# A graph layer of 16 graphs: attention mixes the normalised features before the weight product, and the score sums move to VectorE

### Which function is being tuned?

```
h  = relu(layernorm(x))                    # h0 in the kernel
hw = h @ W                                 # h in the kernel before
s1, s2 = hw @ a1, hw @ a2
e  = leaky_relu(s1[:, :, None] + s2[:, None, :], 0.2) * adj
att = softmax(e, axis=2)
x  = x + elu(att @ hw + beta * hw)
h  = relu(layernorm(x))                    # g in the kernel
q, k, v = h @ Wq.T, h @ Wk.T, h @ Wv.T
rel = adj.T * (q @ k.T);  rel = rel / norm(rel, axis=2)
x  = x + rel @ v
```

### Which lines change?

The order of the two products of the first layer is swapped: instead of h = h0 W and y = att h, the kernel makes mix = (att h0) transposed, from h0 as it lies and the transposed attention (24 matmuls of 512 columns), splits mix, and multiplies it by W (24 matmuls of 256 columns). h0 is no longer transposed, and the h product goes. s1 and s2 are now sums along rows on VectorE: eight multiply-and-sum passes per graph over 128x256 (`project`). ScalarE splits off h0's hi half, GpSimd makes its lo half, ScalarE copies s2's row to SBUF. The softmax is now done for graph `later` (one graph further ahead), the transposes of the attention stand around the t product of the step before, and the statistics of x move to the start of VectorE's step. Only one PSUM bank is left for the scores z. The first graphs' share of this runs ahead of the step loop and inside the first step.

```diff
 # VectorE
+            def project(half, b):
+                wait(dve, z_done[NT - 1], b.before)
+                dve.wait_ge(Wa_turned, 1)
+                dve.wait_ge(h0_done[half], b.now)
+                for t in (2 * half, 2 * half + 1):
+                    for k in range(2):
+                        ins = dve.tensor_tensor_reduce(h0_Wa[:, k, t, :], Wa_rows[:, k, :], h0[:, t, :], 1.0, 0.0, ALU.mult, ALU.add,
+                                                       s_sb[:, t, k:k + 1])
+            def lower_mix(c, b):
+                dve.wait_ge(mix_hi_done[c], b.now)
+                dve.tensor_tensor(mix_lo[:, c, :], ps_C[:, c, :], mix_hi[:, c, :].bitcast(F32),
+                                  ALU.subtract).then_inc(mix_lo_done[c], 1)
-            lower_h0T(b), copy_s(p, b), lower_h(p, b)
 # VectorE's step
                 if last:
                     rel_mask(3, last)
+                if coming:
+                    statistics0(coming)
+                if later and not first:
+                    project(0, later)
+                if cur:
+                    lower_mix(0, cur)
+                if later and not first:
+                    project(1, later)
+                if cur:
+                    lower_mix(1, cur)
...
                 if last:
                     sum_norms(last)
-                if coming and cur:
-                    statistics0(coming)
                     output(0, last)
                     output(1, last)
 # TensorE
+            def mix_product(b):
+                for p in range(2):
+                    wait(pe, v_lo_done[p], b.before)
+                    pe.wait_ge(h0_lo_done[p], b.now)
+                for t in range(NT):
+                    pe.wait_ge(attT_lo_done[t], b.now)
+                h0_hi, h0_lo = h0_parts[b.h0_slot]
+                for c in range(CT):
+                    product(ps_C[:, c, :], [both(h0_hi, h0_lo, j, cols(c)) for j in range(NT)],
+                            [both(attT_hi, attT_lo, j) for j in range(NT)]).then_inc(mix_done[c], 1)
+            def y_product(b):
...
+                for c in range(CT):
+                    pe.wait_ge(mix_lo_done[c], b.now)
                     for t in range(NT):
+                        dst = rows(ps_A, t)
+                        pe.matmul(dst, mix_hi[:, c, cols(t)], W_hi[:, c, :], start=c == 0 and t % 2 == 0, stop=False)
+                        pe.matmul(dst, mix_hi[:, c, cols(t)], W_lo[:, c, :], start=False, stop=False)
+                        mm = pe.matmul(dst, mix_lo[:, c, cols(t)], W_hi[:, c, :], start=False,
+                                       stop=c == CT - 1 and t % 2 == 1)
+                        if c == CT - 1 and t % 2:
+                            mm.then_inc(y_done[t // 2], 1)
 # TensorE's step after the change
+                if cur:
+                    mix_product(cur)
+                if first:
+                    turn_s2(nxt)
+                if cur:
+                    y_product(cur)
...
                     out_product((0, 1), last)
+                    turn_sum_sq(last)
                     out_product((2, 3), last)
                 if cur:
                     turn_g(cur)
+                if later:
+                    turn_s2(later)
                 if nxt:
+                    turn_att(0, nxt)
+                    turn_att(1, nxt)
+                if cur:
+                    t_product(cur)
+                if nxt:
+                    turn_att(2, nxt)
+                    turn_att(3, nxt)
                 if cur:
                     v_product(cur)
                     rel_product(cur, nxt)
 # GpSimd's step: lower_h0 added behind inverse_norm
+                if later:
+                    lower_h0(0, later)
+                    lower_h0(1, later)
```

More of the change, by code:

```diff
@@ L38, in first_norm, with first_norm_count @@
     return [(part, before, before + 1 + i) for i, part in enumerate(tiles)]
+def first_norm_count(half, b):
+    return first_norm(b)[-1 if b.index > 1 else half][2]
 def wait(eng, sem, count):
@@ L46, in run_steps @@
 def run_steps(B, step):
-    for i in range(-1, B + 1):
+    for i in range(B + 1):
         graphs = [Graph(b) if 0 <= b < B else None for b in range(i - 1, i + 4)]
@@ L98, in build @@
         h0 = sb("h0", [NT, C])
-        h0T_hi, h0T_lo = pair("h0T", [CT, N])
-        h_hi, h_lo = pair("h", [NT, C])
+        h0_parts = [pair(f"h0_{slot}", [NT, C]) for slot in range(2)]
+        h0_Wa = sb("h0_Wa", [2, NT, C])
         s_sb = sb("s_sb", [NT, 2])
+        s2_row = sb("s2_row", [N])
         e = sb("e", [NT, N])
@@ L108, in build @@
         attT_hi, attT_lo = pair("attT", [NT, N])
+        mix_hi, mix_lo = pair("mix", [CT, N])
         elu_x = sb("elu_x", [NT, C])
@@ L252, in _, with moments @@
             pool.wait_ge(consts_made, 3)
-            def moments(mom, small, rstd, bias, tiles, mom_done, var_done, rstd_done, bias_done, normal_done,
-                        before, now, small_made=False):
-                wait(pool, normal_done, before)
+            def moments(mom, small, rstd, bias, tiles, mom_done, var_done, rstd_done, bias_done, before, now,
+                        small_made=False):
                 if not small_made:
@@ L267, in moments, with moments0, lower_h0 @@
                 pool.tensor_tensor(bias[:, tiles], small[:, 1, tiles], rstd[:, tiles], ALU.mult).then_inc(bias_done, 1)
-            def moments0(b):
-                for part, before, now in first_norm(b):
+            def moments0(b, parts=(0, 1)):
+                for part, before, now in first_norm(b)[parts[0]:parts[-1] + 1]:
+                    for half in range(2):
+                        wait(pool, h0_done[half], b.before)
                     moments(mom0, small0, rstd0, bias0, slice(part[0], part[-1] + 1), mom0_done, var0_done, rstd0_done,
-                            bias0_done, h0_done, before, now, small_made=b.index == 0)
+                            bias0_done, before, now, small_made=b.index == 0)
             def moments1(half, b):
+                wait(pool, g_done[half], b.before)
                 moments(mom1, small1, rstd1, bias1, two(half), mom1_done[half], var1_done[half],
-                        rstd1_done[half], bias1_done[half], g_done[half], b.before, b.now)
+                        rstd1_done[half], bias1_done[half], b.before, b.now)
+            def lower_h0(half, b):
+                pool.wait_ge(h0_hi_done[half], b.now)
+                hi, lo = h0_parts[b.h0_slot]
+                pool.tensor_tensor(lo[:, two(half), :], h0[:, two(half), :], hi[:, two(half), :].bitcast(F32),
+                                   ALU.subtract).then_inc(h0_lo_done[half], 1)
             def scale_and_add_beta(t, b):
@@ L316, in step @@
                         sum_squares(last)
+                if cur and cur.index == 0:
+                    for t in range(NT):
+                        scale_and_add_beta(t, nxt)
                 if cur:
@@ L342, in _, with normalise0, upper_h0 @@
         def _(act):
[L343 to L350, removed]
+            def normalise0(half, b):
+                for p in range(2):
+                    wait(act, h0_lo_done[p], b.before)
+                wait(act, s_done, b.before)
+                act.wait_ge(bias0_done, first_norm_count(half, b))
+                for t in (2 * half, 2 * half + 1):
+                    ins = act.activation(h0[:, t, :], x_sb[b.slot][:, t, :], ACT.Relu, bias=bias0[:, t:t + 1],
+                                         scale=rstd0[:, t:t + 1])
+                ins.then_inc(h0_done[half], 1)
+            def upper_h0(half, b):
+                wait(act, mix_done[CT - 1], b.index - 1)
+                act.wait_ge(h0_done[half], b.now)
+                act.activation(h0_parts[b.h0_slot][0][:, two(half), :], h0[:, two(half), :],
+                               ACT.Copy).then_inc(h0_hi_done[half], 1)
             def normalise1(half, b):
@@ L357, in normalise1, with copy_s2 @@
                 ins.then_inc(g_done[half], 1)
[L359 to L366, removed]
+            def copy_s2(b):
+                wait(act, z_done[NT - 1], b.before)
+                act.wait_ge(s2_turned, b.now)
+                act.activation(s2_row[:], s2_ps, ACT.Copy).then_inc(s2_copied, 1)
             def scores(t, b):
                 if t == 0:
[L371 to L378, removed]
+                    act.wait_ge(s2_copied, b.now)
+                if t > 0 and b.index > 0:
+                    act.wait_ge(e_done[t - 1], b.now)
+                if t > 1 and b.index == 0:
                     act.wait_ge(e_done[t - 2], b.now)
-                act.activation((z_ps if b.index else first_z_ps)[t % 2], s2_ps if b.index else first_s2_ps, ACT.Prelu,
-                               bias=s_sb[:, t, 0:1], alpha=LEAK).then_inc(z_done[t], 1)
+                act.activation((z_ps if b.index else first_z_ps)[t % 2], s2_row[:], ACT.Prelu, bias=s_sb[:, t, 0:1],
+                               alpha=LEAK).then_inc(z_done[t], 1)
             def exponent(t, b):
```

(187 more changed lines are left out.)

306 lines of the change are left out of this document (135 added, 171 removed).

### What does the profiler show before the change?

How to read it: one execution, slowest core, us unless ns; L and a number is a source line. 1 busy time by engine, 2 the same in 40 slices (tenths; PEclk the granted TensorE clock), 3 DMA queues, 4 the chain that set the end, 5 groups by cost and what they waited for, 6 DMA issues and landing times.

```text
span 507.8 us, 10435 instructions
## 1 busy us (share of the span) xinstructions
PE 496.5 (98%) x3619; PEld 465.1 (92%) x3619; DVE 392.2 (77%) x993; ACT 355.5 (70%) x707; POOL 313.3 (62%) x473
## 2 busy tenths in 40 slices
PE   7898999999999999999999999999999999999997
PEld 7887999989899998999999899999989999998986
DVE  5687778888787887878788887878888786877754
ACT  4758679586776958677686767858676785857643
POOL 3344938748394774938568393856839385573924
PEclk9999999999999999999999999999999999999999
DMA  8110020100202011020200202020020101001011
GB/s 283 49 43 1 1 84 2 55 30 2 84 0 85 2 42 42 2 84 1 84 1 22 64 2 83 1 85 1 1 84 2 43 2 41 2 1 41 2 44 41
DMA packets 18590, 19.54 MB, mean 38 GB/s; under 512 B 614, under 2 KB 18026, under 8 KB 18538
## 3 DMA queue, kind: packets, MB, share of 16 engines
q1 hardware_dynamic: 18538, 18.88, 11.8%
HBM read 10.49 MB, written 8.39 MB: 37 GB/s over the span
## 4 chain that ended last, share of the span: by engine, by line
PE 92%; ACT 3%; DVE 2%; POOL 1%; issue 1%; DMA 1%; DVEq 0%; ACTq 0%; POOLq 0%
PE ps_C L801 9%; PE ps_C L797 9%; PE ps_C L802 9%; PE ps_D L797 8%; PE ps_D L802 8%; PE ps_D L801 8%; PE ps_A L815 5%; PE ps_A L797 4%; PE ps_A L801 4%; PE ps_A L802 4%; PE ps_A L905 3%; PE ps_A L911 3%; PE ps_A L906 3%; PE ps_C L893 3%; PE ps_B L826 3%; PE ps_B L802 1%
## 5 line engine op out<-in xcount | busy, mean ns | idle before, releaser
L280 POOL TENSOR_SCALAR att<-att,row_inv 128x512 f32<-128x512 f32 x64 | 44.7, 698 | 124.4 <-DVE row_inv L568 124.3
L288 POOL TENSOR_TENSOR rel_lo<-rel,rel_hi 128x512 fp32r<-128x512 f32 x64 | 80.9, 1300 | 7.3 <-ACT rel_hi L414 7.1
L355 ACT ACTIVATE g<-x1p,bias,rstd 128x256 f32<-128x256 f32 x64 | 34.8, 591 | 45.2 <-POOL bias L267 45.2
L801 PE MATMUL ps_C<-h_lo,attT_hi 128*128 128x256 f32 x256 | 64.2, 284 | 0.0
L802 PE MATMUL ps_C<-h_hi,attT_lo 128*128 128x256 f32 x256 | 64.0, 280 | 0.0
L802 PE MATMUL ps_D<-v_hi,rel_lo 128*128 128x256 f32 x240 | 60.1, 283 | 0.0
L801 PE MATMUL ps_D<-v_lo,rel_hi 128*128 128x256 f32 x240 | 60.1, 283 | 0.0
L386 ACT ACTIVATE att<-e,minus_max 128x512 f32<-128x512 f32 x64 | 46.4, 725 | 16.5 <-DVE minus_max L562 16.4
L572 DVE TENSOR_TENSOR attT_lo<-ps_A,attT_hi 128x512 fp32r<-128x512 f32 x64 | 42.7, 689 | 13.2 <-ACT attT_hi L391 13.2
L802 PEld LDWEIGHTS ps_C<-h_hi,attT_lo 128*128 128x128 f32 x256 | 48.3, 189 | 0.0
L801 PEld LDWEIGHTS ps_C<-h_lo,attT_hi 128*128 128x128 f32 x256 | 48.1, 188 | 0.1
(11 more groups left out here) (148 smaller groups left out, 1537.5 us busy)
## 6 DMA issues: line engine op xcount, KB each, us to landing
x_sb<-in_x SPq DMA_DIRECT2D x16, 512.0 KB, 4.6
out<-y_out SPq DMA_DIRECT2D x15, 512.0 KB, 3.2
adj_sb<-in_adj SPq DMA_DIRECT2D x1, 1024.0 KB, 8.2
out<-y_out SPq DMA_DIRECT2D x2, 256.0 KB, 2.2
w_stage<-in_L_gnn_W SPq DMA_DIRECT2D x1, 256.0 KB
w_stage<-in_L_gnn_Wv SPq DMA_DIRECT2D x1, 256.0 KB, 4.4
w_stage<-in_L_gnn_Wq SPq DMA_DIRECT2D x1, 256.0 KB, 7.6
w_stage<-in_L_gnn_Wk SPq DMA_DIRECT2D x1, 256.0 KB, 8.6
```

What stands on the lines that cost most here:

```text
L280: pool.tensor_scalar(att[:, t, :], att[:, t, :], row_inv[:, t:t + 1], 1.0, ALU.mult, ALU.mult).then_inc(scaled[t], 1)
L288: pool.tensor_tensor(rel_lo[:, t, :], rel[:, t, :], rel_hi[:, t, :].bitcast(F32), ALU.subtract).then_inc(rel_lo_done[t], 1)
L801: pe.matmul(dst, lhs[k][0], rhs[k][1], start=False, stop=False)
```

### How fast was the old version?

| what | value |
|---|---|
| time, median of 2 runs | 508.95 us (508.16 to 509.74) |
| profiled execution, its own time | 509.59 us |
| its span | 507.8 us |
| TensorE matmul busy | 496.5 us, 98% |
| VectorE busy | 392.2 us, 77% |
| ScalarE busy | 355.5 us, 70% |
| GpSimd busy | 313.3 us, 62% |
| chain of waits | 92% TensorE |
| one VectorE split to a lo half, 128x512 (h0T, h) | 0.69 us |
| one ScalarE pass from PSUM, 128x512 (exp of y) | 0.58 us |
| one GpSimd power for the layer norm / for the row norms | 0.79 / 1.01 us |
| mean granted TensorE clock | 0.995 of full speed |

### What happened to the run time?

Run time went up by 7.9%.

The kernel after the change takes 549.42 us (548.09 to 550.76, two runs) against 508.95 us: 1.079 times as long (95% interval 1.073 to 1.084), 40.5 us more. TensorE has 488 matmuls fewer and yet about the same busy time; what grew is the time in which it waits.

What follows compares the result with a forecast made beforehand. It took VectorE's cycle of about 31 us to bound the kernel, against 29.7 for TensorE before. Thirteen steps added 16 us, the first some 5, less 2 in the last: 527 us, range 498 to 550.

Steps and rivals of the forecast that it cites:

- TensorE saves about 1 us a graph: TensorE, whole step: matmuls and h0's turn removed outweigh those added, saving about 1.0 us of a 29.7 us step.
- VectorE's longer cycle sets the step, at about 31 us: Steady step: VectorE's work, unavoidable idle time and handovers make a cycle of about 31 us, against 29.7 for TensorE before.
- the row sums for the scores: VectorE: eight multiply-and-sum passes over 128x256 per graph, 0.45 us each with accumulator read, 3.6 us in all.
- VectorE's idle time at the output: VectorE at the output: statistics no longer fill the inverse norm's wait, which grows from 0.7 to about 1.8 us a graph.
- the 2.1 of the forecast: VectorE's work per step: forecast to rise from 24.5 to some 26.6 us.
- VectorE's wait for half of y and the exponential: VectorE between mix's last split and the ELU: waits for half of y (0.7 us) and exponential (0.58), about 1.5 us.
- The first step costs some 5 us: First step: it carries two softmaxes, which add some 5 us.
- the last steps give 2 back: Last steps: 2 us are taken off the added time.
- 16 us in the steps: Step loop: thirteen full steps at 1.2 us more each, 16 us.

### Why the prediction had the direction right and the size wrong

It gave 527 us, 18 us more than before; measured were 549.4 us, 40.5 us more.

**The main cause of the measured outcome.** In the steady step (one pass of the loop, behind the first) TensorE stands still until g, the normalised input of the second layer, is there to be transposed. The stretch from y, the output of the first layer, to that turn of g runs through the other engines: exponential, ELU, statistics, norm and normalising. TensorE's own work no longer covers it. Leaving out the ELU's second pass, 1.44 us of VectorE's work inside that stretch, took the step from 31.27 to 29.86 us, 19.8 us over 14 steps, and the kernel from 549.4 to 526.6 us. The other large part, 16 us, was lost in the first step.

**TensorE saves about 1 us a graph: it saved 0.7 us, and lost more in waits.** The two new products, mixing and y, took 8.72 us with their wait of 0.2 us, against the 9.44 us of y, h and h0's turn that they replace. But a step of 31.27 us, against 29.80 before, has some 1.6 us of waiting inside the turn of g, where before there was none; about half a microsecond more is spread over shorter gaps (an estimate, 1.47 + 0.72 - 1.6).

**VectorE's longer cycle sets the step, at about 31 us: nearly the right length (31.27 us) for the wrong reason, which was luck.** The prediction charged the row sums for the scores (3.6 us a graph, measured 2.8) and VectorE's idle time at the output as if all of VectorE's program were in the way. VectorE's busy time rose by 0.9 us a graph (405.9 for 392.2 us over 16), not by the 2.1 of the forecast. With four of the eight row sums left out the kernel took 550.7 us, no less than the 549.4 us of the change. With the statistics of x put back where they fill the idle time before the output, it took 551.1 us. Both sit beside TensorE's mixing or beside its wait for g. The prediction did name the true place, VectorE's wait for half of y and the exponential, as one of VectorE's bubbles (1.5 us, measured 1.8), but it did not follow that chain on to the turn of g, which is where TensorE pays.

The Trainium skill (Perfetto Trace Analysis, Optimization Strategies) says that when the matmul engine idles, one should "optimize those engines that are blocking the critical path". The two runs with 1.4 us a step less on VectorE agree: 22.8 us less without the ELU's second pass, which is on the chain, and no gain without the four row sums, which are not.

**Why the stretch came to light.** Before, the first half of y was done while TensorE worked on the second: its exponential led the second's by 2.9 us, and 1.44 us of the h product stood ahead of the turn of g. After, y adds up over the two channel halves, its two halves end 0.7 us apart, and the h product is gone. Mixing by halves of the nodes, after which the first half's exponential leads by 1.56 us at the same work, took the step to 30.45 us and the kernel to 536.7 us. That the missing h product is the rest is not shown: no run put such work back; by length, its 1.44 us would cover the 0.59 us of waiting for g that mixing by nodes left.

**The first step costs some 5 us, and the last steps give 2 back: both terms were mis-sized, and they are the larger part of the miss.** The first turn of g came 16.0 us later than before (52.14 for 36.18), and the part behind the last turn of g took 3.5 us more (26.5 for 23.0) instead of less. In the first step GpSimd takes graph 0's norm behind the whole softmax of graph 1, and TensorE waits 11.5 us for g. Interleaving the two, with no work left out, cut TensorE's wait to 6.3 us and the kernel to 545.2 us. The rest is only read from the trace: y of graph 0 ends 7.1 us later than before (38.70 for 31.56), since the mixing needs all four tiles of the attention before it can start, and starts at half clock. TensorE's windows after the change (window, length, busy and count, granted clock, DMA share, GB/s):

```profile
26.10:31.30 5.20, 5.19 (x12) 0.51 0.00 0
31.30:34.10 2.80, 2.80 (x13) 1.00 0.00 0
52.14:58.00 5.86, 5.44 (x23) 0.50 0.00 1
526.20:529.60 3.40, 3.32 (x8) 0.51 0.45 154
```

Twelve matmuls of 512 columns took 5.2 us at a granted clock of 0.51 and the next twelve 2.8 us at 1.00; TensorE had waited four times for the attention and 1.5 us for its last lo half (what its rounded copy, the hi half, leaves over) before. The slow half cost 5.2 - 2.8 = 2.4 us. The Trainium skill (TensorE: Matmul & The Clock Gate, What's actually happening) names these two levels, 1.2 and 2.4 GHz, and says that a throttled clock is the state that activity releases; the windows agree.

The clock was at its lower level again after the 11.5 us wait. From the turn of g to the v product the first step took 9.22 us (52.14 to 61.36) where a steady one takes 7.61 (241.12 to 248.73), although it waits a microsecond less inside the turn. The prediction had no term for this lower clock. Nor did it count on waits at the end: in the step of graph 15 TensorE waits 1.4 us for g and 1.1 us for VectorE's output of graph 14, which itself waits 2.3 us for the inverse norm; before, it waited 0.6 us there. Eight matmuls of 512 columns then took 3.4 us at 0.51; in the run with x's statistics put back, with the same two waits, they took 1.9 us at 1.00, and the part behind the last turn 25.1 us. So of the 3.5 us about 1.5 are the lower clock, and about 2 are the waits (an estimate from these rows).

**Sum.** Forecast: 16 us in the steps, 5 in the first, -2 in the last, 19 in all, given as 18. Measured: 20.7 in the steps (14 instead of 13, 1.47 us each instead of 1.2), 1.0 between graphs 0 and 1, 16.0 in the first, 3.5 at the end, 41.2 in all between the two profiled executions.

### What carries over to other kernels?

When a change takes work off the bottleneck engine, ask first what that work was covering: find each chain that leaves the engine and returns to it, and compare its length with the engine's work in between, since time saved there can return as waiting, as it did here. Added work on a helper engine is free or dear by where it stands, so price it against the waits of its own place and not by the engine's busy total. And count the steps that are unlike the rest by themselves: here the first step alone lost as much as ten steady ones, and behind its wait of 11.5 us TensorE worked for another 6 us at a granted clock of 0.50.

### What did the runs show that was not expected?

- Row sums on VectorE over 128x256 run closer together than their length: 0.42 us each, 0.345 us from start to start, their 0.08 us accumulator reads included.
- The same mixing on TensorE in 48 matmuls of 256 columns instead of 24 of 512 cost almost nothing more: mixing by nodes took 5.64 us (250.62 to 256.26 in its trace) against 5.62 us.
- VectorE at 74% of the span, less than in the kernel before, carried 15% of the chain of waits instead of 2%: the share of busy time told nothing of it.
- Of two executions with the same waits of 1.43 and 1.10 us in the last step, TensorE's granted clock fell to 0.51 behind them in one and stayed at 1.00 in the other (the kernel after, and the one with x's statistics put back): 3.4 against 1.9 us for the same eight matmuls.
